# The head of a decoder layer by halves: x in four transfers, first weights in quarters, new head tables

**Profiler page.** One profiled execution on the slowest core, in us unless ns is written; L12 is line 12 of the kernel. 1 busy time (PEld: TensorE's weight loads), 2 busy tenths in 40 slices (PEclk: granted clock), 3 DMA queues, 4 the chain that ended last, 5 costly groups with the idle time before them and its releaser, 6 DMA issues. The chain is left out here.

```text
span 599.0 us, 14120 instructions
## 1 busy us (share of the span) xinstructions
PE 572.8 (96%) x4416; PEld 483.7 (81%) x4416; DVE 493.8 (82%) x1150; ACT 352.9 (59%) x1136; POOL 286.2 (48%) x324
## 2 busy tenths in 40 slices
PE   5989999999999999999999999998889999999998
PEld 5868888888888889888888898987667777777786
DVE  6999977977977986987888798796887887877776
ACT  3438557657657666556664686756746356365543
POOL 3367754845663664664575576646932112111000
PEclk9999999999999999999999999999999999999999
DMA  8200201100200200200100000243201011012000
GB/s 279 72 0 4 88 1 36 54 2 6 82 0 0 88 0 0 88 0 0 52 35 0 19 3 1 89 147 128 82 4 64 20 46 63 23 44 65 3 10 19
DMA packets 17009, 25.64 MB, mean 43 GB/s; under 512 B 2880, under 2 KB 12608, under 8 KB 16832
## 3 DMA queue, kind: packets, MB, share of 16 engines
q1 hardware_dynamic: 16960, 25.03, 12.3%
HBM read 17.55 MB, written 1.05 MB: 31 GB/s over the span
## 5 line engine op out<-in xcount | busy, mean ns | idle before, releaser
L947 POOL TENSOR_TENSOR sa_qt<-sa_rope_cos,sa_rope_sin 128x512 f32<-128x512 f32 x32 | 41.2, 1287 | 43.1 <-DVE sa_rope_sin L798 41.4
L884 ACT ACTIVATE sa_v<-bank 128x256 f32<-128x256 f32 x64 | 24.5, 383 | 63.2 <-PE bank L268 63.1
L857 ACT ACTIVATE sa_ex<-sa_okb,sa_minus_top 128x64 f32<-128x64 f32 x128 | 43.0, 341 | 23.8 <-DVE sa_minus_top L750 23.8
L266 PE MATMUL bank<-ht_hi,sa_qk_hi 128*128 128x512 f32 x128 | 55.2, 431 | 1.0 <-DVE sa_gate L803 0.8
L947 POOL TENSOR_TENSOR sa_kt<-sa_rope_cos,sa_rope_sin 128x512 f32<-128x512 f32 x32 | 41.3, 1290 | 25.9 <-DVE sa_rope_sin L798 25.9
L266 PE MATMUL bank<-sa_vg_hi,ht_hi 128*128 128x512 f32 x128 | 53.0, 414 | 0.5 <-DVE sa_rope_sin L798 0.5
L268 PE MATMUL bank<-sa_vg_hi,ht_lo 128*128 128x512 f32 x128 | 50.5, 395 | 0.0
L267 PE MATMUL bank<-sa_vg_lo,ht_hi 128*128 128x512 f32 x128 | 50.5, 394 | 0.0
L268 PE MATMUL bank<-ht_hi,sa_qk_lo 128*128 128x512 f32 x128 | 50.4, 394 | 0.0
L267 PE MATMUL bank<-ht_lo,sa_qk_hi 128*128 128x512 f32 x128 | 50.2, 392 | 0.0
L796 DVE TENSOR_TENSOR sa_rope_cos<-bank,con 128x512 f32<-128x512 f32 x64 | 44.0, 687 | 5.9 <-PE bank L268 5.3
(11 more groups left out here) (208 smaller groups left out, 1832.6 us busy)
## 6 DMA issues: line engine op xcount, KB each, us to landing
sa_qk_raw<-in_wqk SPq DMA_DIRECT2D x8, 512.0 KB, 3.5
sa_vg_raw<-in_wvg SPq DMA_DIRECT2D x8, 512.0 KB, 3.2
sa_wo_raw<-in_wo SPq DMA_DIRECT2D x8, 256.0 KB, 2.9
xf_kt<-xf_rot_hi SPq DMA_DIRECT2D x16, 128.0 KB, 2.1
xf_qt<-xf_rot_hi SPq DMA_DIRECT2D x16, 128.0 KB, 2.1
xf_w_raw<-in_w SPq DMA_DIRECT2D x2, 640.0 KB, 4.4
xf_w_raw<-in_w SPq DMA_DIRECT2D x1, 1152.0 KB, 6.9
xs<-in_x SPq DMA_DIRECT2D x2, 512.0 KB, 4.6
```

The costliest lines, as they stand in the source:

```text
L266: pe.matmul(out, w_hi, m_hi, start=first, stop=False)
L857: ins = act.activation(ex[:, s, u, :], okb[:, s, u, :], ACT.Exp, bias=minus_top[:, s, u:u + 1], accum_out=total[:, buffer_of(i, g, 4), u:u ...
L947: pool.tensor_tensor(dst[:, h, c * HALF:(c + 1) * HALF], rope_cos[:, s, :], rope_sin[:, s, :], ALU.add).then_inc(roped, 1)
```

**Timings so far.**

| | before |
|---|---|
| time, median of 3 runs | 600.68 us |
| the profiled execution: its own time, its span | 600.84 us, 599.0 us |
| TensorE busy in the span | 572.8 us (96%) |
| VectorE busy | 493.8 us (82%) |
| ScalarE busy | 352.9 us (59%) |
| GpSimd busy | 286.2 us (48%) |
| granted TensorE clock, mean | 1.00 |

**Computes.**

```python
def _L0_attn_ref(hs, Wq, Wk, Wv, Wg, Wo, Ws1, Ws2, bs2, g_norm_weight):   # hs = _layernorm(x)
    q = _rope((hs @ Wq.T).reshape(B, T, H, DK), cos, sin)
    k = _rope((hs @ Wk.T).reshape(B, T, H, DK), cos, sin)
    v = (hs @ Wv.T).reshape(B, T, H, DV)
    s = jnp.clip(hs @ Ws1.T @ Ws2.T + bs2, -CLAMP, CLAMP)     # the slots
    z, es, enz = jax.lax.cumlogsumexp(s, axis=2), jnp.exp(s), jnp.exp(-z)
    A = causal(q @ k.T * scale)
    qv = softmax(enz * (A @ es))
    o = causal((qv * enz) @ es.T) @ v
    g = hs @ Wg.T
    return (rms_norm(o) * g_norm_weight * g * sigmoid(g)) @ Wo.T
x = x + _L0_attn_ref(_layernorm(x), ...)
x = x + _L0_xattn_ref(_layernorm(x), ...)
x = x + _L0_ffn_ref(_layernorm(x), ...)
```

**Patch.** x is loaded in four transfers instead of two; the table of constants comes in three, the identity first. The norm, the turns and the parts of normed x are split by halves: the first half goes through norm, turns and slot product before the second half is normed. The first query and key weights are split into high and low part in four quarters. The value weights are loaded ahead of ws2. TensorE's idle matmuls at the start use a zeroed tile and no longer wait for the constants. ScalarE loads its table at once. `u_full` lies in another tile. The head's tables gain the steps of the second half (NORM, TURN, HIGH, LOW, U, US), of the weights (QKH, VGH, W2H, W2L, TRI) and are reordered; the rotary tables (RT) come much later on VectorE. The loop over the pairs is unchanged but for its semaphore counts.

```diff
-    def vector_stats(self, dve, x_in):
-        for half in range(2):
...
+    def vector_stats(self, dve, x_in, two):
+        dve.wait_ge(x_in[two], 16)
+        for b in range(2 * two, 2 * two + 2):
+            dve.bn_stats(out=self.stats[:, b, :], in_=self.xs[:, b, :]).then_inc(self.stats_done, 1)
+    def vector_variance(self, dve, half):
...
+    def tensor(self, pe, half, between=lambda half: None):
+        for b in range(4):
+            pe.wait_ge(self.hn_done, 4 * half + b + 1)
             for kc in range(KC):
...
     def sync(sp):
+        for two in range(3):
+            x_two(two)
+        sp.dma_start(ident, a["constants"][:, C_ID:C_ID + P]).then_inc(ident_in, 16)
+        x_two(3)
         sp.dma_start(ws1_raw[:, :, :], a["ws1"]).then_inc(ws1_in, 16)
         sp.dma_start(qk_raw[:, :, :], a["wqk"][0]).then_inc(qk_in, 16)
+        sp.dma_start(con[:, C_COS:C_ALL], a["constants"][:, C_COS:C_ALL]).then_inc(con_in, 16)
+        sp.dma_start(vg_raw[:, :, :], a["wvg"][0]).then_inc(vg_in, 16)
         sp.dma_start(ws2_raw[:, :, :], a["ws2"]).then_inc(ws2_in, 16)
-        sp.dma_start(vg_raw[:, :, :], a["wvg"][0]).then_inc(vg_in, 16)
+        sp.dma_start(con[:, 0:C_ID], a["constants"][:, 0:C_ID]).then_inc(tri_in, 16)
...
-        norm.tensor(pe, before=lambda half: keep_clocked((22, 6)[half]))
-        keep_clocked(10)
+        def slot_inputs(half):
+            pe.wait_ge(ws1_lo_done, 1)
...
+        pe.wait_ge(blank_set, 1)
+        for _ in range(15):
+            pe.matmul(banks[7][:, 0:TOK], blank, blank, start=True, stop=True)
+        pe.wait_ge(ident_in, 16)
+        norm.tensor(pe, 0, between=lambda half: keep_clocked(1))
+        keep_clocked(8)
...
-        norm.vector_stats(dve, x_in)
-        norm.vector_norm(dve, 0)
-        norm.vector_norm(dve, 1)
+        dve.memset(blank, 0.0).then_inc(blank_set, 1)
+        norm.vector_stats(dve, x_in, 0)
+        norm.vector_stats(dve, x_in, 1)
+        norm.vector_variance(dve, 0)
+        norm.vector_stats(dve, x_in, 2)
+        norm.vector_norm(dve, 0)
+        norm.vector_stats(dve, x_in, 3)
+        norm.vector_variance(dve, 1)
...
-        norm.vector_low(dve)
+        norm.vector_low(dve, 0)
...
+        norm.scalar(act, 0)
+        def query_weights(j):
...
+            act.activation(qk_hi[:, :, w], qk_raw[:, :, w], ACT.Copy).then_inc(qk_hi_done, 1)
...
-        pool.wait_ge(norm.hn_done, SEQS)
-        pool.wait_ge(qk_hi_done, 1)
-        pool.tensor_tensor(qk_lo[:, :, :], qk_raw[:, :, :], qk_hi[:, :, :].bitcast(F32), ALU.subtract).then_inc(qk_lo_done, 1)
+        for j in range(QUARTERS):
+            w = slice(j * DK, (j + 1) * DK)
+            pool.wait_ge(qk_hi_done, j + 1)
+            pool.tensor_tensor(qk_lo[:, :, w], qk_raw[:, :, w], qk_hi[:, :, w].bitcast(F32), ALU.subtract).then_inc(qk_lo_done, 1)
...
-H_PE = [("QK", 0, -1), ("QK", 1, -1), ("VG", 0, -1), ("VG", 1, -1), ("VG", 2, -1), ("VG", 3, -1), ("VG", 4, -1),
+H_PE = [("U", 0, -1), ("TURN", 1, -1), ("QK", 0, -1), ("QK", 1, -1), ("U", 1, -1), ("VG", 0, -1), ("VG", 1, -1),
...
-H_DVE = [("RA", 0, -1), ("VG", 0, -1), ("VG", 1, -1), ("QK", 0, -1), ("QK", 1, -1), ("VG", 2, -1), ("VG", 3, -1),
+H_DVE = [("NORM", 1, -1), ("US", 0, -1), ("LOW", 1, -1), ("QK", 0, -1), ("US", 1, -1), ("VG", 0, -1), ("W2L", 0, -1),
+    ("VG", 1, -1), ("QK", 1, -1), ("VG", 2, -1), ("VG", 3, -1), ("RA", 0, -1), ("SN", 0, -1), ("SN", 1, -1),
...
+H_ACT = [("QKH", 0, -1), ("QKH", 1, -1), ("QKH", 2, -1), ("HIGH", 1, -1), ("QKH", 3, -1), ("VGH", 0, -1),
+    ("W2H", 0, -1), ("VG", 0, -1), ("VG", 1, -1), ("VG", 2, -1), ("W2P", 0, -1), ("WOHI", 0, 0), ("VG", 3, -1),
```

More of the change, by code:

```diff
@@ L79 @@
 LEAD = 4
+QUARTERS = 4
 LAST_ORDER = ((6, 0), (6, 1), (6, 2), (7, 0), (7, 1), (6, 3), (7, 2), (7, 3))
@@ L150 @@
     ("SUM", 3), ("MS", 2), ("QK", 5), ("MS", 3), ("SN", 1), ("QK", 6), ("QK", 7), ("QKLO", 0)]
-H_PE = [("QK", 0, -1), ("QK", 1, -1), ("VG", 0, -1), ("VG", 1, -1), ("VG", 2, -1), ("VG", 3, -1), ("VG", 4, -1),
[9 rows of a table removed]
-H_DVE = [("RA", 0, -1), ("VG", 0, -1), ("VG", 1, -1), ("QK", 0, -1), ("QK", 1, -1), ("VG", 2, -1), ("VG", 3, -1),
[8 rows of a table removed]
-H_ACT = [("VG", 0, -1), ("VG", 1, -1), ("VG", 2, -1), ("VG", 3, -1), ("RS", 0, -1), ("W2P", 0, -1), ("VG", 4, -1),
[6 rows of a table removed]
-H_POOL = [("QK", 0, -1), ("QK", 1, -1), ("QK", 2, -1), ("WO", 0, 0), ("QK", 3, -1), ("SN", 0, -1), ("QK", 4, -1),
[4 rows of a table removed]
+H_PE = [("U", 0, -1), ("TURN", 1, -1), ("QK", 0, -1), ("QK", 1, -1), ("U", 1, -1), ("VG", 0, -1), ("VG", 1, -1),
[9 rows of a table added]
+H_DVE = [("NORM", 1, -1), ("US", 0, -1), ("LOW", 1, -1), ("QK", 0, -1), ("US", 1, -1), ("VG", 0, -1), ("W2L", 0, -1),
[9 rows of a table added]
+H_ACT = [("QKH", 0, -1), ("QKH", 1, -1), ("QKH", 2, -1), ("HIGH", 1, -1), ("QKH", 3, -1), ("VGH", 0, -1),
[7 rows of a table added]
+H_POOL = [("WO", 0, 0), ("QK", 0, -1), ("WOLO", 0, 0), ("QK", 1, -1), ("QK", 2, -1), ("SN", 0, -1), ("QK", 3, -1),
[4 rows of a table added]
 PROJECTING = {"QK", "VG", "ST", "SN", "CS", "W2P", "VGHI", "VGLO", "QKHI", "QKLO"}
@@ L248, in every_turn @@
         if step in dict(extra):
-            dict(extra)[step]()
+            dict(extra)[step](n)
         else:
@@ L287, in __init__ @@
         self.turned, self.hi_done, self.lo_done = sem("turned"), sem("hi_done"), sem("lo_done")
-    def vector_stats(self, dve, x_in):
-        for half in range(2):
[L291 to L299, removed]
+    def vector_stats(self, dve, x_in, two):
[3 more added lines that the diff above has]
+    def vector_variance(self, dve, half):
+        seqs = slice(4 * half, 4 * half + 4)
+        for b in range(4 * half, 4 * half + 4):
+            dve.wait_ge(self.stats_done, b + 1)
+            dve.bn_aggr(out=self.mv[:, b, :], in_=self.stats[:, b, :]).then_inc(self.mv_done, 1)
+        dve.wait_ge(self.mv_done, 4 * half + 4)
+        dve.tensor_scalar(self.var_eps[:, seqs, 0], self.mv[:, seqs, 1], EPS, None, ALU.add).then_inc(self.var_done, 1)
     def vector_norm(self, dve, half):
@@ L313, in pool, with scalar, vector_low @@
             pool.tensor_tensor(self.rstd[:, seqs, 0], self.var_eps[:, seqs, 0], self.minus_half[:, seqs], ALU.pow).then_inc(self.rstd_done, 1)
[L315 to L319, removed]
-            for kc in range(KC):
[L321 to L328, removed]
+    def tensor(self, pe, half, between=lambda half: None):
+        for b in range(4):
+            pe.wait_ge(self.hn_done, 4 * half + b + 1)
+            for kc in range(KC):
+                mm = pe.transpose(self.banks[2 * half + kc][:, b * TOK:(b + 1) * TOK],
+                                  self.hn[:, 4 * half + b, kc * P:(kc + 1) * P], self.ident)
+                if b == 3:
+                    mm.then_inc(self.turned, 1)
+                else:
+                    between(half)
+    def scalar(self, act, half):
+        for n in range(2 * half, 2 * half + 2):
+            kc = n % 2
             act.wait_ge(self.turned, n + 1)
             act.activation(self.ht_hi[:, kc, half * HALF:(half + 1) * HALF], self.banks[n][:, :], ACT.Copy).then_inc(self.hi_done, 1)
-    def vector_low(self, dve, steps=range(4)):
-        for n in steps:
-            half, kc = n // 2, n % 2
+    def vector_low(self, dve, half):
+        for n in range(2 * half, 2 * half + 2):
+            kc = n % 2
             cols = slice(half * HALF, (half + 1) * HALF)
@@ L430, in slot_attention @@
     v, gate = sb("v", [P, SEQS, 2 * DK]), sb("gate", [P, SEQS, 2 * DK])
-    u_full = gate[:, 0:4, :].rearrange("p b c -> p (b c)")
     es, es_t = sb("es", [P, SEQS, 2 * SLOTS]), sb("es_t", [P, ALL])
@@ L434, in slot_attention @@
     att, okb, ex = sb("att", [P, 2, 4, TOK]), sb("okb", [P, 2, 4, SLOTS]), sb("ex", [P, 2, 4, SLOTS])
+    u_full = att[:, :, :, :].rearrange("p s u t -> p (s u t)")
     qe, qet, w2t = sb("qe", [P, 2, 4, SLOTS]), sb("qet", [P, 2, 2, TOK]), sb("w2t", [P, 2, 2, 2, TOK])
@@ L437, in slot_attention @@
     og, junk = sb("og", [P, 2, 4, DK]), sb("junk", [P, 4, DK])
+    blank = junk[:, 0, :]
     wo_raw, wo = sb("wo_raw", [P, 2, DIM]), sb("wo", [P, 2, DIM])
@@ L449, in slot_attention @@
     con_in, ws1_in, ws2_in, gnorm_in, wo_in = sem("con_in"), sem("ws1_in"), sem("ws2_in"), sem("gnorm_in"), sem("wo_in")
-    qk_in, vg_in = sem("qk_in"), sem("vg_in")
+    qk_in, vg_in, ident_in, tri_in, blank_set = sem("qk_in"), sem("vg_in"), sem("ident_in"), sem("tri_in"), sem("blank_set")
     ws1_hi_done, ws1_lo_done, ws2_hi_done, ws2_done = sem("ws1_hi_done"), sem("ws1_lo_done"), sem("ws2_hi_done"), sem("ws2_done")
@@ L459, in slot_attention, with qk_split @@
     drain_apart = {n: sem("drain_" + n) for n in COUNTS if n != "CS"}
+    def qk_split(r):
+        return r + QUARTERS
     def wait_filled(engine, r, f):
@@ L493, in sync, with x_two @@
     def sync(sp):
[L494 to L497, removed]
+        def x_two(two):
+            seqs = slice(2 * two, 2 * two + 2)
```

(96 more changed lines are left out.)

**Estimate beforehand.** VectorE was taken to set the pace in the head, TensorE afterwards. VectorE savings of 0.8, 1.50 and some 1.4 us gave a ceiling of 3.7 us; 2.5 us of it was taken, predicting 598.2 us, range 596.4 to 600.2.

**Outcome.** The kernel needs nearly the same time, 0.17% more.

| | before | after |
|---|---|---|
| time, median of 20 runs each | 600.70 us (600.41 to 600.89) | 601.58 us (601.10 to 602.50) |
| ratio after to before, 95% interval | | 1.0017 (1.0010 to 1.0023) |
| the profiled execution: its own time, its span | 600.84 us, 599.0 us | 601.47 us, 599.7 us |
| TensorE, VectorE busy | 572.8, 493.8 us | 574.9, 494.9 us |

What follows compares the result with a forecast made beforehand.

Steps and rivals of the forecast that it cites:

- The first statistics start 0.8 us earlier: VectorE's opening: a first transfer of half the size lets statistics start at some 3.4 instead of 4.16 us, 0.8 us earlier.
- The idle 1.50 us for the second half of x is filled: VectorE's opening: the second pair of transfers and the first half's norm should fill its 1.50 us idle.
- The copy that took 1.85 us beside GpSimd falls elsewhere, which saves up to 1.4 us: VectorE's 128x512 copy beside GpSimd's weight subtraction (16.05 to 18.69 us): some 1.4 us over a free one, perhaps held up again.
- The slot product starts near 11 us, the second half's turns cost 1 us: TensorE's head: slot product near 11 instead of 14.24 us; about 1 us of turns fall behind it, leaving 2 to 2.5 us.
- The value weights' low part ends near 17 us: GpSimd before the value projections: low part ends near 17 instead of 18.69 us, after ScalarE's copy; again about 2 us gained.
- Nothing later has slack, so what is saved stays saved: After the opening: VectorE time saved before 30 us reaches TensorE, busy throughout 50 to 60 us, and should last to the end.
- the strongest way to the other side: ScalarE's value-weights copy behind the second half, or another table turn, blocks TensorE and VectorE 4 us: 602 us; chance of slower 0.09.

**Why the prediction was wrong.**

The main cause of the slowdown is the table load of 1.28 us that the moved rotary sine puts before the last tanh of the first pair. With that load made earlier, where ScalarE is idle, and nothing else changed, the kernel took 600.50 us, level with the 600.54 us of the kernel before (ratio 1.0001, 0.9992 to 1.0010), where the change as it stands took 601.58 us. That no gain was left to set against it has a second cause: in the new opening more of GpSimd's instructions hold up VectorE's, for 2.95 us instead of 1.42, and 0.37 us is all that is left of what the earlier start won. The steps of the prediction, one by one:

- *The first statistics start 0.8 us earlier.* Right in kind, mis-sized: 3.58 instead of 4.16 us, 0.58 us.
- *The idle 1.50 us for the second half of x is filled.* Right: of the 1.72 us that VectorE idled up to the slots' clamp, 0.40 us are left, for the first half's norm.
- *The copy that took 1.85 us beside GpSimd falls elsewhere, which saves up to 1.4 us.* This is the step that failed first. The copy is one of several instructions from SBUF to SBUF that GpSimd holds up, and the new order sets more of them beside it: the second half's norm beside the quarters of the query weights (0.95 us longer than free), the second slot input beside the scaled output weights and the rotated queries (0.48 and 0.91 us), the rotary angles beside the rotated keys (0.61 us). That is 2.95 us instead of 1.42. The sum closes: 0.58 + 1.32 won, 1.53 lost, 0.37 us left, and the clamp of the first slots, VectorE's first step behind the opening, starts 0.36 us earlier (28.81 instead of 29.17 us). The prediction called the risk by name (perhaps again beside such a subtraction), but did not count it. With this work of GpSimd cut to 8 columns, the kernel took 600.43 us, 1.15 us less; that cut removes the 1.42 us of before as well, and the kernel before was not run with it.
- *The slot product starts near 11 us, the second half's turns cost 1 us.* Right: 11.00 us, and the turns fill 12.46 to 13.34 us. It did not bound the head: VectorE had no wait for it in the changed kernel, and only 0.51 us once GpSimd's work was cut.
- *The value weights' low part ends near 17 us.* Mis-sized: it ends at 18.33 us, 0.36 us before the old time, since ScalarE's copy waits for the second half's high parts, up to 14.60 us, and a last quarter of the query weights. With the table load moved and the work of GpSimd above cut, the kernel took 599.35 us; with this low part cut to 8 columns too, 598.69 us. So the gain stood behind three waits and not one; with all three gone, and with them part of GpSimd's work, the kernel is 1.99 us below the 600.68 us of the kernel before.
- *Nothing later has slack, so what is saved stays saved.* This is the step that turned the sign. The first attention mask on VectorE starts 0.83 us ahead, at 41.62 instead of 42.45 us (0.47 us of that is rotary tables put off to 81 us). Then the last tanh of the first pair waits for the table load of 1.28 us and is 0.58 us late, at 45.04 instead of 44.46 us, and the first mask of the loop over the pairs is 0.60 us late, at 93.69 instead of 93.09 us. So the lead of 0.83 us was lost on ScalarE between 43 and 47 us. The prediction read the changed order of VectorE and TensorE and passed over the place of the sine in ScalarE's, an engine that is busy 59% of the span.

What it named as the strongest way to the other side, the value weights' copy or another turn of the tables blocking TensorE and VectorE for 4 us up to 602 us, is not what happened: TensorE waited 0.51 us for these weights. Another turn did cost time, but on ScalarE and 1.08 us of it; that the measured 601.58 us lies near 602 is chance. The copy of the second pair's slot weights, for which TensorE waits 0.67 us at 48 us, was a rival that fell: moved earlier, the kernel took 601.60 us.

The Trainium skill, "SBUF — State Buffer", section "Who interferes with whom", says that VectorE and GpSimd share a port pair which one of them holds for a whole instruction, and that a VectorE instruction with two SBUF inputs or in a two-port mode takes part while one with a single SBUF input outside those modes does not. The traces agree: in the kernel before the copy ended at 18.97 us, 0.28 us after GpSimd's subtraction (18.69 us), in the changed kernel the second copy ended at 19.93 us, 0.28 us after GpSimd's scaling of the output weights (19.65 us), and the products read from PSUM kept their 0.68 to 0.69 us beside GpSimd's subtraction of 2.40 us in the changed kernel. The same skill's "ScalarE: Activation LUTs", section "What ACT_TABLE_LOAD costs", gives a switch of tables some 1.28 us for the load and 1.38 us more for a drain. Here the load took 1.28 us, and no more is seen: it began 0.02 us after the activation before it had ended, and the next one began 0.01 us behind it.

**What to carry to other kernels.**

Where an order is changed, list for each engine what its instructions stand beside afterwards: a VectorE step from SBUF to SBUF beside a GpSimd step can eat all that an earlier start wins, here 1.5 of 1.9 us. A function with a table of its own has two places, its load and the reload after it; put both where ScalarE idles, and follow the chain over an engine that is busy 59% of the time as closely as over the one at 96%. A wait at the bottleneck is no proof of its cause: TensorE's wait of 0.67 us for the second pair's slot weights, once removed, came back at the next product, and the time did not change (601.60 instead of 601.58 us).

**What was not expected of the hardware.**

When GpSimd's work beside the opening was cut to 8 columns and VectorE's instructions ran free, more than half of the 2.95 us came back as other waits at once (0.51 us for a product, 0.94 us for a tanh, 0.21 us between two gates), so that 1.01 us were seen at the clamp and 1.15 us in the time. And the runs of the changed kernel lie further apart than those of the kernel before: 601.10 to 602.50 against 600.41 to 600.89 us over 20 runs each. The kernel before has a spread of another shape: of its 44 runs beside the experiments 40 lie between 600.27 and 600.98 us and four between 602.46 and 602.65 us, for which no profile was kept.

One possible source of the changed kernel's spread shows in the profiles. TensorE's idle matmuls at the start begin at 2.02 to 2.03 us in all six with the new opening, 0.213 us apart, and then run 0.111 us apart, about half of that. The granted clock of the whole stretch reads 1.00, but the trace's first clock record, which reads 1.00, begins only where the step is: at 5.94 us in the changed kernel's profile and at 7.84 us in that of the kernel with the table load moved, GpSimd's work beside the opening cut and the value weights' low part cut. For the time before it the trace holds no clock. Since the 30 matmuls stand ahead of the first turns, they ended about 0.9 us later there, and the slot product began at 11.90 instead of 11.00 us. Their rows in the timelines, first of the changed kernel, then of the kernel with all three edits:

```profile
2.03 5.45 PE L561 MATMUL bank<-sa_junk 128*128 128x128 f32 x30 [2.03 <-DVE sa_junk L739]
```

```profile
2.02 6.36 PE L562 MATMUL bank<-sa_junk 128*128 128x128 f32 x30 [2.02 <-DVE sa_junk L740]
```

By its factor of about two and by the record of 1.00 that begins with it, the step is that from the lower of TensorE's two levels to the upper (1.2 and 2.4 GHz). That it makes the spread of the times is not shown: only one of the six profiles has it that late, the kernel before makes the same step (its first clock record begins at 8.37 us), and no run varied the idle matmuls.
